# Attention on one core: the loop over pairs of heads written out, constants in place of counts in registers

## The chip, the core and the metric

The kernel runs on one core of a Trainium2 chip. The metric is the device time of one execution in microseconds. The core has TensorE (PE, matmuls; PEld its weight loads), VectorE (DVE), ScalarE (ACT), GpSimd (POOL) and SyncE (SP), which here issues all transfers. Each engine has its own stream of instructions, and they meet at semaphores.

## The reference

The input x is 2 x 64 x 48 x 512, that is two images of S = 3072 tokens with 512 channels. It computes:

```
g   = group norm of x over 32 groups of 16 channels
qkv = g @ w_qkv                            (8 heads of 64)
a   = softmax(q @ k.T / 8 + row_tab[rel. row] + col_tab[rel. column])
out = x + (a @ v) @ w_out
```

The bias of a pair of tokens hangs on the head and on the difference of their rows and of their columns alone.

## The kernel before

**Three stages.** The first (to some 445 us) computes the norm and the projections of q, k and v, as high and low parts, and stores them in DRAM. The second is the attention. The third multiplies by w_out in 12 tiles of 512 tokens and adds x.

**The attention's order.** It goes through 8 heads (h), in each through HG = 12 groups of 512 queries (gg; six of each image), in each through NP = 12 pairs of key tiles, taken two by two in NK = 6 steps (k). So there are 96 groups, G = 12 h + gg. Every engine walks the same three loops in a function of its own called `head`, and what it does in which step is written out by hand:

- TensorE (lines 676 to 694): the approximate scores for the row maxima of a later unit (`max_unit`, line 594), the scores of the pairs of step k (`scores`, lines 628 to 644), the products with v of the step before (`products`, line 658), and once a group, in step 3, the sums over keys (`key_sums`, line 668).
- ScalarE (815 to 834): the exponentials of the pairs (`exp`, line 784, into a ring of PT = 8 buffers pT), once a group a copy of the output and, in step 2, a copy of half of acc (`copy_acc`, line 810), which waits for GpSimd's last add of the group before; and in groups 1 to 7 of heads 0 to 6 the bias table of the next head (line 788).
- GpSimd (888 to 896): it sums the exponentials over the pairs, 11 adds a group of 128 x 1024 elements (`add_pair`, line 882), into acc_p and the last one into acc. From head 1 on it has nothing else.
- VectorE (1078 to 1095): for each of 12 units a group a maximum over scores plus bias (`max_unit`, line 1016), and once a group the add of the two halves of acc (`add_halves`, 1039), the reciprocals (1046), the join and the normalisation of the output.
- SyncE (441 to 511): the loads of q, k, v, bias rows, the row of maxima (`set_max_row`, 403), and the stores of the output.

**What binds the engines.** An exponential waits for its scores (`pair_filled`), and for the buffer of pT to be read by TensorE (`pair_used`) and by GpSimd (`pool_added`) eight pairs before. `copy_acc` waits for `pool_added`, `add_halves` for `copy_acc`, and what follows on VectorE, the maxima for which TensorE waits before it overwrites their banks, comes behind it in order. `add_pair` waits for the exponential and for its own add before, since that wrote what it reads:

```python
                pool.wait_ge(exp_done, NP * G + s + 1)
                wait(pool, pool_added, ADDS * G + s - 1)
```

(lines 873 and 874; `wait`, lines 262 to 265, is a helper that leaves out waits for 0 or less.) The last add of a group waits for `acc_halved` too (line 878).

**The loop.** `over_heads` (lines 275 to 281) calls `head` for head 0 with constants, then in a loop of three turns for two heads each, in which h and so G are values of a register, then for head 7 with constants. Each engine runs this loop for itself, with no meeting at its end. In it a count to wait for, such as ADDS * G + s - 1, is worked out by register operations of the engine's sequencer. VectorE's `max_unit` in all heads counts its units in a register of its own (`unit_reg`, lines 904, 905 and 1012), waits for `stats_step` (1013), and waits for `unit_filled` against that register (1014).

Of the kernel before, what the change touches and what calls it, by code (L numbers as in the profile page):

```python
# [13 lines left out]
HEADS, D = 8, 64  # L14
# [12 lines left out]
NU = GT * NCB  # L27
# [73 lines left out]
def pair_buffer(gg, s):  # L101
    return (NP * gg + s) % PT
# [7 lines left out]
def attention_kernel(nc, xT, w_qkv, w_out, row_win, col_win, row_pairs, col_pairs, less_pairs, neg_lo,  # L110
                     onehots, avg_in, outT):
    with ExitStack() as ctx:  # L112
# [3 lines left out]
        def sem(name):  # L116
            return ctx.enter_context(nc.semaphore(name))
# [80 lines left out]
        stats_step = sem("stats_step")  # L198
# [30 lines left out]
        unit_filled = sem("unit_filled")  # L229
# [32 lines left out]
        def wait(eng, s, value):  # L262

            if not (isinstance(value, int) and value <= 0):
                eng.wait_ge(s, value)
# [6 lines left out]
                if n == 0 and between:  # L272
                    between()

        def over_heads(eng, head):

            head(0, 0, True, False)
            with eng.Fori(0, HEADS // 2 - 1) as i:
                head(2 * i + 1, 1, False, False)
                head(2 * i + 2, 0, False, False)  # L280
            head(HEADS - 1, 1, False, True)

        def unit_at(gg, k, i):


            return divmod(gg * NU + 2 * k + i + LEAD, NU)
# [14 lines left out]
        def _(sp):  # L301
# [104 lines left out]
            def store_o(h, gg):  # L406

                sp.wait_ge(o_normed, 2 * (HG * h + gg + 1))
                head, b, g = h + gg // HG, gg // NG % B, gg % NG
                sp.dma_start(o_dram[b, bass.ds(head, 1), :, g * GQ:(g + 1) * GQ].rearrange("h d n -> (h d) n"), o_norm[:]  # L410
                             ).then_inc(o_stored, 16)
# [29 lines left out]
            def head(h, odd, first, last):  # L441
                for gg in range(HG):
# [63 lines left out]
                    if reload:  # L506
# [3 lines left out]
                        sp.wait_ge(pair_filled, NP * (G + 1))  # L510
                        load_k(nh, nb, BLOCKS[gg][2])

            over_heads(sp, head)
            store_o(HEADS - 1, HG - 2)

            sp.wait_ge(pair_filled, NP * NGROUPS)
# [2 lines left out]
            for n in range(NT3):  # L519
# [7 lines left out]
                i = n // 2 + 2  # L527
# [10 lines left out]
        def _(pe):  # L538
# [137 lines left out]
            def head(h, odd, first, last):  # L676
                for gg in range(HG):
                    G = HG * h + gg
                    for k in range(NK):
# [13 lines left out]
                        if k == SUM_BATCH and not (first and gg == 0):  # L693
                            key_sums(h, gg - 1)

            over_heads(pe, head)
            products(HEADS - 1, HG - 1, NP - 2)
            products(HEADS - 1, HG - 1, NP - 1)

# [21 lines left out]
        def _(act):  # L721
# [77 lines left out]
            def stage_o(h, gg):  # L799
                G = HG * h + gg  # L800
                act.wait_ge(pair_used, NP * (G + 1))
                wait(act, o_joined, G)
                nc.scalar.activation(o_stage[:], ps_o[D:128], ACT.Copy).then_inc(o_staged, 1)
# [29 lines left out]
                            if not last:  # L833
                                bias_column(1 - odd, d, j)

            over_heads(act, head)
            stage_o(HEADS - 1, HG - 1)
            high_o(1)
            copy_acc(HEADS - 1, HG - 1)
# [3 lines left out]
        @block.gpsimd  # L843
        def _(pool):
            for q in range(ROW_PAIRS * ROW_PARTS):
                p, part = divmod(q, ROW_PARTS)
                row, col, less = (pair_t[:, p % 2, i:j] for i, j in ((0, WR), (WR, WR + CB), (WR + CB, WR + 2 * CB)))
                if part == 0:
                    pool.wait_ge(pair_in[p % 2], 48 * (p // 2 + 1))
                    nc.gpsimd.tensor_tensor(col, col, less, ALU.subtract).then_inc(cols_less, 1)  # L850
                    pool.wait_ge(cols_less, p + 1)
                wait(pool, rows_ready, q)
                nc.gpsimd.tensor_tensor(  # L853
                    piece_sum.rearrange("p (u j) -> p u j", j=CB),
                    row[:, part * UP:(part + 1) * UP].unsqueeze(2).to_broadcast([128, UP, CB]),
                    col.unsqueeze(1).to_broadcast([128, UP, CB]), ALU.add).then_inc(rows_summed, 1)

            projection_over(pool)
            nc.gpsimd.memset(ones[:], 1.0).then_inc(ones_set, 1)

            def build_bias(d):

                pool.wait_ge(bias_in, 32)
                nc.gpsimd.tensor_tensor(
                    bias[:, 0, d, :].rearrange("p (u j) -> p u j", j=CB),
                    row_t[:].unsqueeze(2).to_broadcast([128, UR, CB]),
                    col_t[:, d, :].unsqueeze(1).to_broadcast([128, UR, CB]), ALU.add
                ).then_inc(bias_ready, CB)

            def add_pair(h, gg, s):  # L870

                G = HG * h + gg
                pool.wait_ge(exp_done, NP * G + s + 1)
                wait(pool, pool_added, ADDS * G + s - 1)
                src = acc_p[:] if s > 1 else pT[:, pair_buffer(gg, 0)]
                if s == NP - 1:

                    wait(pool, acc_halved, G)
                    dst = acc
                else:  # L880
                    dst = acc_p
                nc.gpsimd.tensor_tensor(dst[:], src, pT[:, pair_buffer(gg, s)], ALU.add).then_inc(pool_added, 1)  # L882

            for d in BIAS_ORDER:
                build_bias(d)
            pool.wait_ge(onehots_set, 1)

            def head(h, odd, first, last):
                for gg in range(HG):
                    for k in range(NK):  # L890

                        for n in range(2 * k - 2, 2 * k):
                            if n > 0:
                                add_pair(h, gg, n)
                            elif n < 0 and not (first and gg == 0):
                                add_pair(h, gg - 1, NP + n)

            over_heads(pool, head)
            for n in (NP - 2, NP - 1):
                add_pair(HEADS - 1, HG - 1, n)  # L900

        @block.vector
        def _(dve):
            unit_reg = dve.alloc_register("units")
            dve.reg_mov(unit_reg, 0)
            for s, value in ((proj_done, PROJ0), (lo_done, LO0), (v_done, V0),
                             *((q, QKST0) for q in qk_stored), *((q, VST0) for q in v_stored)):
                dve.sem_inc(s, value)
# [94 lines left out]
            def max_unit(h, odd, gl, u, banks, early=False):  # L1003

                G, t, c = HG * h + gl, u // NCB, u % NCB
                tile = gl % NG * GT + t
                cb, a = tile // NA, tile % NA
                if early and gl == 0 and t == 0:
                    dve.wait_ge(bias_ready, CB * (c + 1))
                elif gl % HG < NG and gl % 2 == 0 and u == 0:  # L1010
                    dve.wait_ge(bias_ready, CB * (ND * (h + gl // HG) + NCB + cb))
                dve.reg_add(unit_reg, unit_reg, 1)
                dve.wait_ge(stats_step, 3)
                dve.wait_ge(unit_filled, unit_reg)
                row = (IMG_H - TR - TR * a) * CB
                nc.vector.tensor_tensor_reduce(  # L1016
                    out=junk[:, c, :], in0=banks.rearrange("p a n -> p (a n)"),
                    in1=bias[:, (odd + gl // HG) % 2, cb - c + NCB - 1, row:row + KU], scale=1.0, scalar=LOWEST,
                    op0=ALU.add, op1=ALU.max, accum_out=maxes[:, gl % 2, t, c:c + 1]).then_inc(unit_maxed, 1)
                if c == NCB - 1:  # L1020
                    dve.wait_ge(unit_maxed, NU * G + u + 1)
                    if t == 0:

                        wait(dve, max_row_in[gl % 2], 16 * GT * (HG // 2 * h + gl // 2))
                    nc.vector.tensor_reduce(neg_max[:, gl % 2, t:t + 1], maxes[:, gl % 2, t, :],
                                            mybir.AxisListType.X, ALU.max, negate=True).then_inc(max_ready, 1)
# [51 lines left out]
            def head(h, odd, first, last):  # L1078
                for gg in range(HG):
                    for k in range(NK):  # L1080
                        for i in range(2):
                            gl, u = unit_at(gg, k, i)
                            if not (last and gl >= HG):
                                max_unit(h, odd, gl, u, ps_max)
                            if (k, i) == (0, 0) and not (first and gg < 2):
                                normalise(h, gg - 2)
                            if (k, i) == (1, 0) and not (first and gg == 0):
                                join_o(h, gg - 1)
                            if (k, i) == (HALF_BATCH, 0) and not (first and gg == 0):
                                add_halves(h, gg - 1)  # L1090
                            if k >= INV_BATCH and i == 0 and not (first and gg == 0):
                                invert(h, gg - 1, k - INV_BATCH)
                            if last and (gg, k, i) == (HG - 1, COPY_BATCH, 1):
                                dve.wait_ge(unit_maxed, NU * NGROUPS)
                                low_o(0)

            over_heads(dve, head)
            normalise(HEADS - 1, HG - 2)
            join_o(HEADS - 1, HG - 1)
            low_o(1)  # L1100
# [69 lines left out]
```

## Time and profile before

| what | us |
|---|---|
| median of 3 runs | 3251.94 (3251.72 to 3252.86) |
| the profiled execution, its own time | 3253.56 |
| its span, first to last instruction | 3251.8 |
| TensorE busy | 3136.3 (96%) |
| GpSimd busy | 2619.3 (81%) |
| VectorE busy | 2111.3 (65%) |
| ScalarE busy | 1748.8 (54%) |

The granted clock of TensorE was 0.991 of full over the span. Rows name an engine, a line of the kernel, an operation and its tiles (out<-in). A "q" behind an engine means its sequencer: branches, register operations, waits and the issue of transfers, which aren't counted as busy. A wait is put down to the instruction that released it by the profile; "issue" is idle time in which the engine waited for nothing that the profile shows.

### The profile page before, as it was taken

Reading aid. Unit: us, or ns where it says so; the run is one execution under the profiler, and the core shown is the slowest. Engines: PE = TensorE matmul, PEld = TensorE weight load, DVE = VectorE, ACT = ScalarE, POOL = GpSimd, SP = SyncE. Lnnn points to the kernel's source line nnn. Section 1 sums busy time; section 2 is a strip of 40 time slices with the busy share of each in tenths; the row PEclk is TensorE's granted clock in tenths of the full one; section 3 lists DMA queues with packets and bytes.
Section 4 is the critical chain, followed back from the end, with each engine's and each line's share of the span. In section 5 each row is a group of like instructions: output and inputs, shape, how many; then the busy total and the mean of one; then the engine's idle time right before and its main releaser. Section 6 shows DMA issues by size and latency. Waiting matters only on the chain. (4 is left out here: it accounts for less than half of the span.)

```text
span 3251.8 us, 62349 instructions
## 1 busy us (share of the span) xinstructions
PE 3136.3 (96%) x21128; PEld 1966.1 (60%) x21128; DVE 2111.3 (65%) x3643; ACT 1748.8 (54%) x2163; POOL 2619.3 (81%) x1166
## 2 busy tenths in 40 slices
PE   4999969999999999999999999999999999999989
PEld 3888845555555555555555555555555555555567
DVE  6444435777777777776777777767777777766544
ACT  2333315764676467645764676457646764444421
POOL 0222228999999999999999999999999999999930
PEclk9999979999999999999999999999999999999999
DMA  5888881121212121212121212121212121312146
GB/s 222 226 226 226 234 201 28 34 52 45 59 34 52 45 59 34 52 45 61 34 52 45 59 34 52 45 61 33 53 45 59 34 52 45 109 33 63 38 162 230
DMA packets 269597, 266.10 MB, mean 82 GB/s; under 512 B 179920, under 2 KB 190288, under 8 KB 267728
## 3 DMA queue, kind: packets, MB, share of 16 engines
q1 hardware_dynamic: 269264, 261.91, 29.4%
q8 instruction: 179, 2.93, 0.4%
q14 instruction: 154, 1.26, 0.1%
HBM read 153.09 MB, written 108.53 MB: 80 GB/s over the span
## 5 line engine op out<-in xcount | busy, mean ns | idle before, releaser
L882 POOL TENSOR_TENSOR acc_p<-acc_p,pT 128x1024 f32<-128x1024 f32 x864 | 2063.4, 2388 | 83.8 <-ACT pT L784 2.4
L1016 DVE CUSTOM_DVE_ANT_0 junk<-ps,bias 128x1024 bf16<-128x1024 f32 x1152 | 1409.5, 1224 | 740.7 <-PE ps L594 726.7
L784 ACT ACTIVATE pT<-ps 128x1024 f32<-128x1024 f32 x1152 | 1125.4, 1029 | 839.6 <-PE ps L639 820.9
L658 PE MATMUL ps<-pT,v_sb 128*64 128x512 f32 x4608 | 1115.8, 605 | 0.0
L639 PE MATMUL ps<-q_rows,rows 63*128 63x256 f32 x4608 | 917.2, 279 | 0.0
L628 PE MATMUL ps<-q_hi,k_st 64*128 64x512 f32 x2304 | 908.6, 394 | 8.2 <-DMA q_rows<-neg_max 7.6
L630 PE MATMUL ps<-q_hi,k_st 64*128 64x512 f32 x2304 | 911.9, 396 | 0.0
L632 PE MATMUL ps<-q_rows,k_st 64*128 64x512 f32 x2304 | 897.9, 390 | 0.0
L639 PEld LDWEIGHTS ps<-q_rows,rows 63*128 63x128 f32 x4608 | 863.8, 187 | 14.7
L594 PEld LDWEIGHTS ps<-k_max,q_hi 64*128 64x128 f32 x2304 | 299.5, 185 | 479.7 <-DVE maxes L1016 394.0
L594 PE MATMUL ps<-k_max,q_hi 64*128 64x512 f32 x2304 | 538.3, 448 | 40.8 <-DMA k_max<-k_scratch 19.0
L658 PEld LDWEIGHTS ps<-pT,v_sb 128*64 128x64 f32 x4608 | 279.5, 136 | 471.7 <-issue 333.0
L628 PEld LDWEIGHTS ps<-q_hi,k_st 64*128 64x128 f32 x2304 | 426.1, 185 | 78.7 <-issue 11.1
L632 PEld LDWEIGHTS ps<-q_rows,k_st 64*128 64x128 f32 x2304 | 426.7, 185 | 24.3
L630 PEld LDWEIGHTS ps<-q_hi,k_st 64*128 64x128 f32 x2304 | 428.3, 186 | 0.0
L788 ACT ACTIVATE bias<-row_t,col_t 128x120 bf16<-128x120 f32 x560 | 375.2, 918 | 0.0
L853 POOL TENSOR_TENSOR piece_sum<-pair_t 128x448 f32<-128x448 f32 x80 | 76.2, 952 | 279.0 <-DVE pieces L992 278.9
L882 POOL TENSOR_TENSOR acc_p<-pT 128x1024 f32<-128x1024 f32 x96 | 229.2, 2387 | 32.3 <-ACT pT L784 23.4
L882 POOL TENSOR_TENSOR acc<-acc_p,pT 128x1024 f32<-128x1024 f32 x96 | 228.4, 2379 | 8.8
L1046 DVE RECIPROCAL ps<-ps 128x128 f32<-128x128 f32 x192 | 184.2, 960 | 1.2 <-PE ps L668 1.2
L576 PE MATMUL ps<-x_hi,w_hi 128*128 128x512 f32 x384 | 150.8, 393 | 8.2 <-DVE x_lo L965 7.9
L576 PE MATMUL ps<-x_lo,w_hi 128*128 128x512 f32 x384 | 150.5, 392 | 0.0
(67 smaller groups left out, 2096.2 us busy)
## 6 DMA issues: line engine op xcount, KB each, us to landing
q_scratch<-qk_stage SPq DMA_DIRECT2D x96, 256.0 KB, 4.0
k_scratch<-qk_stage SPq DMA_DIRECT2D x96, 256.0 KB, 4.2
q_hi<-q_scratch SPq DMA_DIRECT2D x192, 128.0 KB, 2.8
k_st<-k_scratch SPq DMA_DIRECT2D x48, 512.0 KB, 3.9
rows_scratch<-pieces SPq DMA_DIRECT2D x80, 224.0 KB, 4.1
rows<-rows_scratch SPq DMA_DIRECT2D x40, 448.0 KB, 4.9
x_sb<-in_xT SPq DMA_DIRECT2D x8, 1536.0 KB, 10.6
v_scratch<-v_stage SPq DMA_DIRECT2D x48, 256.0 KB, 4.0
```

The costliest lines, as they stand in the source:

```text
L576: mm = nc.tensor.matmul(bank, lhs, rhs, start=(k == 0), stop=(k == len(steps) - 1))
L594: mm = nc.tensor.matmul(banks[:, half, :], q_hi[at, gl % 3, t * 128:(t + 1) * 128], k_max[at, gl // NG % B, c, :], start=True, stop=True)
L628: nc.tensor.matmul(ps[:, up, :], k_hi, q_hi[0:D, q_at, :], start=i < 2, stop=False, skip_group_check=True)
L630: nc.tensor.matmul(ps[:, low, :], k_lo, q_hi[D:128, q_at, :], start=i < 2, stop=False, skip_group_check=True)
L632: mm = nc.tensor.matmul(ps[:, up, :], k_hi, q_rows[0:D, par, :], start=False, stop=i >= 2, skip_group_check=True)
L639: mm = nc.tensor.matmul(ps[:, low, qb * n:(qb + 1) * n], rows[D:KB, c_low - g // 2 + NCB - 1, row * CB:row * CB + 128], q_rows[D:KB, par, ...
L658: mm = nc.tensor.matmul(ps_o[half * D:(half + 1) * D, :], v_sb[:, j, :], pT[:, pair_buffer(at, s), half, :], start=(s == 0), stop=(s == NP ...
L784: nc.scalar.activation(pT[:, pair_buffer(gg, s)], ps[:, bank:bank + 2, :], ACT.Exp).then_inc(exp_done, 1)
L788: nc.scalar.activation(bias[:, odd, d, :].rearrange("p (u j) -> p u j", j=CB)[:, :, j], row_t[:], ACT.Identity, bias=col_t[:, d, j:j + 1]) ...
L882: nc.gpsimd.tensor_tensor(dst[:], src, pT[:, pair_buffer(gg, s)], ALU.add).then_inc(pool_added, 1)
L1016: nc.vector.tensor_tensor_reduce(out=junk[:, c, :], in0=banks.rearrange("p a n -> p (a n)"), in1=bias[:, (odd + gl // HG) % 2, cb - c + NC ...
L1046: nc.vector.reciprocal(ps_inv[:, at], ps_x[:, at]).then_inc(inv_ready, 1)
```

## The change

`over_heads` no longer makes a loop: it calls `head` eight times with a constant h, and all five engines use it so. The adds, matmuls and transfers, their order and what they wait for stay the same; every count is now a constant. VectorE's own count of units goes, and with it the wait for `stats_step`, and the wait for `unit_filled` takes the constant NU * G + u + 1 (NU = 12).

```diff
--- before.py
+++ after.py
@@ -272,13 +272,10 @@
                 if n == 0 and between:
                     between()
 
-        def over_heads(eng, head):
-
-            head(0, 0, True, False)
-            with eng.Fori(0, HEADS // 2 - 1) as i:
-                head(2 * i + 1, 1, False, False)
-                head(2 * i + 2, 0, False, False)
-            head(HEADS - 1, 1, False, True)
+        def over_heads(head):
+
+            for h in range(HEADS):
+                head(h, h % 2, h == 0, h == HEADS - 1)
 
         def unit_at(gg, k, i):
 
@@ -510,7 +507,7 @@
                         sp.wait_ge(pair_filled, NP * (G + 1))
                         load_k(nh, nb, BLOCKS[gg][2])
 
-            over_heads(sp, head)
+            over_heads(head)
             store_o(HEADS - 1, HG - 2)
 
             sp.wait_ge(pair_filled, NP * NGROUPS)
@@ -693,7 +690,7 @@
                         if k == SUM_BATCH and not (first and gg == 0):
                             key_sums(h, gg - 1)
 
-            over_heads(pe, head)
+            over_heads(head)
             products(HEADS - 1, HG - 1, NP - 2)
             products(HEADS - 1, HG - 1, NP - 1)
 
@@ -833,7 +830,7 @@
                             if not last:
                                 bias_column(1 - odd, d, j)
 
-            over_heads(act, head)
+            over_heads(head)
             stage_o(HEADS - 1, HG - 1)
             high_o(1)
             copy_acc(HEADS - 1, HG - 1)
@@ -895,14 +892,12 @@
                             elif n < 0 and not (first and gg == 0):
                                 add_pair(h, gg - 1, NP + n)
 
-            over_heads(pool, head)
+            over_heads(head)
             for n in (NP - 2, NP - 1):
                 add_pair(HEADS - 1, HG - 1, n)
 
         @block.vector
         def _(dve):
-            unit_reg = dve.alloc_register("units")
-            dve.reg_mov(unit_reg, 0)
             for s, value in ((proj_done, PROJ0), (lo_done, LO0), (v_done, V0),
                              *((q, QKST0) for q in qk_stored), *((q, VST0) for q in v_stored)):
                 dve.sem_inc(s, value)
@@ -1009,9 +1004,7 @@
                     dve.wait_ge(bias_ready, CB * (c + 1))
                 elif gl % HG < NG and gl % 2 == 0 and u == 0:
                     dve.wait_ge(bias_ready, CB * (ND * (h + gl // HG) + NCB + cb))
-                dve.reg_add(unit_reg, unit_reg, 1)
-                dve.wait_ge(stats_step, 3)
-                dve.wait_ge(unit_filled, unit_reg)
+                dve.wait_ge(unit_filled, NU * G + u + 1)
                 row = (IMG_H - TR - TR * a) * CB
                 nc.vector.tensor_tensor_reduce(
                     out=junk[:, c, :], in0=banks.rearrange("p a n -> p (a n)"),
@@ -1094,7 +1087,7 @@
                                 dve.wait_ge(unit_maxed, NU * NGROUPS)
                                 low_o(0)
 
-            over_heads(dve, head)
+            over_heads(head)
             normalise(HEADS - 1, HG - 2)
             join_o(HEADS - 1, HG - 1)
             low_o(1)

```

## Rows read from the trace of the kernel before

**Rows 1.** Part 1 of the page: busy us, share of the span, instructions.

```profile
PE 3136.3 (96%) x21128; PEld 1966.1 (60%) x21128; DVE 2111.3 (65%) x3643; ACT 1748.8 (54%) x2163; POOL 2619.3 (81%) x1166
```

**Rows 2.** Closing adds of line 882, GpSimd: count, durations, first and last start (head 0, loop, head 7).

```profile
L882 POOL TENSOR_TENSOR acc<-acc_p,pT x11: 2365/2387/2400, 524.1 to 802.0; 128x1024 f32<-128x1024 f32 x11
...
L882 POOL TENSOR_TENSOR acc<-acc_p,pT x73: 2358/2381/2392, 829.7 to 2781.6; 128x1024 f32<-128x1024 f32 x73
...
L882 POOL TENSOR_TENSOR acc<-acc_p,pT x10: 2384/2387/2393, 2809.3 to 3059.1; 128x1024 f32<-128x1024 f32 x10
```

**Rows 3.** A group's adds but first and last: busy, mean ns, idle; head 0, heads 1-2, head 7.

```profile
L882 POOL TENSOR_TENSOR acc_p<-acc_p,pT 128x1024 f32<-128x1024 f32 x80 | 190.7, 2383 | 11.5
...
L882 POOL TENSOR_TENSOR acc_p<-acc_p,pT 128x1024 f32<-128x1024 f32 x180 | 429.2, 2385 | 14.1
...
L882 POOL TENSOR_TENSOR acc_p<-acc_p,pT 128x1024 f32<-128x1024 f32 x91 | 216.7, 2381 | 13.0
```

**Rows 4.** Line 265 on GpSimd's sequencer: head 0 (560 to 805), heads 1 and 2 (900 to 1442).

```profile
L265 POOLq EVENT_SEMAPHORE  x97: 17/17/2450, 561.9 to 804.4; - x97
...
L265 POOLq ALU_OP  x219: 32/32/35, 901.1 to 1440.5; - x110
L265 POOLq EVENT_SEMAPHORE  x20: 17/17/17, 908.6 to 1423.3; - x20
```

**Rows 5.** GpSimd's timeline about one add of head 0, and line 265 there.

```profile
693.44 2.39 POOL L882 TENSOR_TENSOR acc_p<-pT 128x1024 f32<-128x1024 f32 x1
695.97 2.41 POOL L882 TENSOR_TENSOR acc_p<-acc_p,pT 128x1024 f32<-128x1024 f32 x1
...
L265 POOLq EVENT_SEMAPHORE  x1: 17/17/17, 695.9 to 695.9; - x1
```

**Rows 6.** Line 668 on TensorE, four matmuls a group: head 0, heads 1 and 2, head 7.

```profile
L668 PE MATMUL ps<-acc_h,ones x40: 379/379/379, 538.7 to 781.3; 128*64 128x256 f32 x40
...
L668 PE MATMUL ps<-acc_h,ones x80: 379/379/379, 916.3 to 1430.5; 128*64 128x256 f32 x80
...
L668 PE MATMUL ps<-acc_h,ones x40: 379/379/431, 2813.9 to 3063.2; 128*64 128x256 f32 x40
```

**Rows 7.** Timeline: a group's last exponentials and GpSimd's closing add, groups 0 and 93.

```profile
518.73 1.94 ACT L784 ACTIVATE pT<-ps 128x1024 f32<-128x1024 f32 x2 [2.48 <-PE ps L639]
...
524.14 2.37 POOL L882 TENSOR_TENSOR acc<-acc_p,pT 128x1024 f32<-128x1024 f32 x1
...
3042.74 1.94 ACT L784 ACTIVATE pT<-ps 128x1024 f32<-128x1024 f32 x2 [2.48 <-PE ps L639]
...
3059.09 2.39 POOL L882 TENSOR_TENSOR acc<-acc_p,pT 128x1024 f32<-128x1024 f32 x1
```

**Rows 8.** Waits (us in total, times, longest): head 0, heads 1 and 2, head 7.

```profile
ACT ps L810 <- POOL acc L882: 3.5, 3, 2.0
...
ACT ps L810 <- POOL acc L882: 49.9, 20, 2.9
...
ACT ps L810 <- POOL acc L882: 34.5, 10, 3.6
```

**Rows 9.** The chain that ended last: its piece on GpSimd (start us, us, what).

```profile
3118.40 2.38 POOLq L112
```

**Rows 10.** TensorE's branches, and the idle time behind the first on TensorE and GpSimd.

```profile
L278 PEldq COMPARE_BRANCH  x3: 83/4460/4533, 1464.3 to 2767.1; - x3
...
1469.04 0.50 PE L594 MATMUL ps<-k_max,q_hi 64*128 64x512 f32 x2 [2.35 <-issue]
...
1478.07 2.38 POOL L882 TENSOR_TENSOR acc_p<-acc_p,pT 128x1024 f32<-128x1024 f32 x1 [0.84 <-ACT pT L784]
```

**Rows 11.** VectorE's register additions of line 1012; TensorE's waits for VectorE over the span.

```profile
L1012 DVEq ALU_OP  x1149: 40/40/52, 461.4 to 3064.8; - x192
...
PE ps L594 <- DVE maxes L1016: 17.1, 31, 3.0
```

**Rows 12.** A window: us, busy of PE, PEld, DVE, ACT, POOL, clock, DMA share, GB/s.

```profile
600.00:700.00 100.00, 100.00 (x726) 58.66 (x726) 71.28 (x128) 75.70 (x99) 94.45 (x40) 1.00 0.22 54
```

## The prediction

> **What bounds the kernel now.** The page of the profile says TensorE: it is busy 96% of the span, GpSimd 81%, VectorE 65%, ScalarE 54% [rows 1]. That is an average over stages. The edit touches the attention, which is most of the span, and there I read GpSimd's own rows first, because it does the same add (acc_p plus a pair of pT) eleven times in each group of 512 queries and nothing else.
>
> The start times of the adds that close a group (the ones that write acc) give GpSimd's period. In head 0, written out with constants: (802.0 - 524.1) / 10 = 27.79 us. In the six heads of the loop: (2781.6 - 829.7) / 72 = 27.11 us. In head 7, written out again: (3059.1 - 2809.3) / 9 = 27.76 us [rows 2]. So the two heads that already have the form that the change gives to all run 0.65 to 0.68 us a group slower on this engine than those in registers. The adds themselves last much the same, 2383, 2385 and 2381 ns; what differs is the idle time between them: 11.5 us over 80 adds is 144 ns in head 0, 14.1 us over 180 is 78 ns in the loop, 13.0 us over 91 is 143 ns in head 7 [rows 3]. Eleven times 65 ns is 0.72 us, about the difference of the periods.
>
> Why: an add waits for the exponential of its pair (line 873) and, through the helper of line 265, for GpSimd's own previous add (line 874, since it reads what that wrote). In head 0 there are 97 separate semaphore instructions at line 265 for 98 adds. In the loop there are 20 for 220, one a group (the wait for acc_halved); the rest are register operations [rows 4]. One place shows the order: an add of head 0 runs 693.44 to 695.83, the separate wait passes at 695.9, and the next add starts at 695.97 [rows 5]. My reading: with constants the wait for its own previous add is an instruction that the sequencer has to get past before it hands on the next add; with registers that wait rides on the add.
>
> Does that period reach the end? TensorE's period, from the matmuls of line 668 (four a group, the last about 0.2 us after the first), is (781.3 - 538.7 - 0.2) / 9 = 26.93 us in head 0, 27.05 in heads 1 and 2, and (3063.2 - 2813.9 - 0.2) / 9 = 27.68 in head 7 [rows 6]. In head 0 TensorE runs ahead, by 0.86 us a group. How far it may, two engines' rows show: the closing add starts 3.5 us after the group's last exponential in group 0 (518.73 + 1.94, against 524.14), 14.4 us in group 93, in head 7 (3042.74 + 1.94, against 3059.09) [rows 7]. There it ends: ScalarE's copy of acc waits 34.5 us over 10 groups for GpSimd in head 7, against 3.5 us in head 0 [rows 8]; VectorE's add of the halves waits for that copy (line 1037), and TensorE for the maxima queued behind the add. TensorE is then held to GpSimd's pace. At the end of the attention the chain of what ended last goes through GpSimd's last add (its drain at 3118.40 is the first piece of length [rows 9]), and what follows to the end of the span is the output projection, about 131 us. GpSimd's adds, one behind the other, set when that tail starts.
>
> **The change part by part.** GpSimd, heads 1 to 6. 72 periods go from 27.11 to a written-out head's. With head 0's 27.79: 72 x 27.79 = 2000.9 us in place of 1951.9, **+49.0 us**. With head 7's 27.76: 1998.7, +46.8. Counted otherwise, 792 adds by 65.4 ns is +51.8. I take head 0's, since heads 1 to 6 also build the next head's table on ScalarE and load its tensors, which head 7 doesn't; the other two are the bounds.
>
> The loop's own instructions. There are two backward branches (the third falls through). On TensorE such a branch takes 4.5 us, and the array idles 2.35 us behind the first. GpSimd idles 0.84 us a little after its own. The view puts that down to ScalarE's pT, but ScalarE is 10 us and more ahead there, so I take it to be GpSimd's sequencer [rows 7, 10]. Less the usual 0.08, twice, that is 1.5 us on the path. It lies inside the 1951.9, so it is already netted in the +49.0. TensorE's stalls are hidden by its lead over GpSimd [rows 7]. If that cover were gone they would cost 4.7 us.
>
> The runtime page of the Trainium skill (Runtime: NRT & Kernel Launch, section Instruction fetch mechanics) says that a taken branch to a target outside the fetched window stalls until it is fetched, and that this is a reason to prefer full unrolling. The traces' 4.5 us branches agree; as a rule it speaks for a faster kernel, and by it alone the sum would be about -1.5 us on GpSimd's path where the rows give +49.0.
>
> TensorE, ScalarE and SyncE lose their register operations and get constants, as in head 0: TensorE, not held there, runs a group in 26.93 us against 27.05 [rows 6]. That is between 0 and 72 x 0.12 = 8.6 us in its favour, and worth nothing at the end while GpSimd needs 27.79. What is late next is GpSimd's add, and TensorE stands idle for the difference of 0.86 us a group once its lead is used: from group 13 or so ((14.4 - 3.5) / 0.86), not from head 7.
>
> VectorE is the one engine whose head 0 changes too: its 1,149 register additions of 40 ns go, and TensorE is idle behind VectorE only 17.1 us in 31 waits [rows 11]. Nothing of that is on GpSimd's path except in the first 14 units, before any exponential: at most 14 x 0.04 = 0.6 us. I count nothing and keep -0.6 for the range. No DMA is added or dropped, no queue reordered, no wait put in front of another: SyncE's transfers stay where they were.
>
> The sum: +49.0 - 0 = +49.0 us. The profiled execution has a span of 3251.8 and its own time is 3253.56 us, 1.6 above the median of the runs, 3251.94. I add to the median: 3300.9 us.
>
> **The rivals.**
> No change: the added heads keep the loop's order of waits on GpSimd (that the two waits are placed otherwise would then hang on something else in heads 0 and 7 than on their constants), so the period stays 27.1 and only the branches' 1.5 us go: 3250.4 us. This is also what the rule on branches gives. Against it: 97 of the 98 adds read in head 0 have the wait apart, from source that is the same for all heads [rows 4]. Chance 0.05.
>
> Faster: TensorE sets the end, as its 96% suggest, and gets back its two stalls and up to 0.12 us a group: 4.7 + 8.6 = 13.3 us, 3238.6 us. This decides only if GpSimd's period falls under 26.93, that is if the idle time between adds is under 26.93 / 11 - 2.384 = 0.064 us; both forms are above, 78 and 144 ns [rows 3]. Chance 0.02.
>
> Slower still: the hold comes now in groups in which ScalarE builds the table as well, which head 7 never shows. ScalarE is 75.7% busy in such a stretch of head 0 [rows 12], 21.0 us of 27.79, and waits 3.45 us a group when held [rows 8], 24.5 together. If it couldn't keep up (it decides once 3.3 us more a group are lost), exponentials would come late, the lead of 14.4 us would run down and GpSimd would wait for pT. At 1 us in each of the 7 groups a head that build, 6 heads, that is +42: 3343 us. Against it: in the loop's groups the copy already waited 49.9 us in 20 groups, and GpSimd's adds kept their 78 ns [rows 3, 8]. Chance 0.04.
>
> **How the numbers follow.** Mine has 0.89. Its bounds are +46.8 - 0.6 and +51.8, so 3298.1 to 3303.7; runs differ by 1 us, and add times by some ns between stretches (5 ns over 792 adds is 4 us), so 3294 to 3306. That leaves the three rivals out, 0.11. What a measurement of this kernel can tell from no change is 0.2%, 6.5 us: faster 0.02, within 0.05, slower 0.93.
>
> **What would show it.** Right: no branch rows; GpSimd's closing adds 27.76 to 27.8 us apart in all heads; idle time of about 143 ns before each of 1,056 adds, with one separate semaphore instruction each; TensorE's line 668 at 26.93 us to about group 13 and then at GpSimd's period, with idle time at line 594 in every group put down to VectorE; ScalarE's copy waiting near 3.45 us a group where the loop has 2.5; GpSimd's drain near 3167 us and what follows unchanged. Wrong: adds still 78 ns apart in heads 1 to 6 (then the first rival), idle time on GpSimd before adds that ends with pT (the third), or closing adds 27.79 us apart with an end that does not move, which would mean that GpSimd never set it.

## The result

The changed kernel takes 3298.16 us (median of 4 runs, 3296.49 to 3299.55), the kernel before 3251.83 us beside it: 1.0139 times as long, with a 95% interval of 1.0124 to 1.0154, or 46.3 us. Forecast were 3300.9 us and a range of 3294 to 3306.

**The profile after.** The closing adds of the kernel after (line 882 is now 879; count, durations, first and last start) in head 0, in heads 1 to 6, in head 7:

```profile
L879 POOL TENSOR_TENSOR acc<-acc_p,pT x11: 2368/2387/2403, 520.3 to 798.3; 128x1024 f32<-128x1024 f32 x11
...
L879 POOL TENSOR_TENSOR acc<-acc_p,pT x72: 2379/2390/2396, 826.1 to 2798.6; 128x1024 f32<-128x1024 f32 x72
...
L879 POOL TENSOR_TENSOR acc<-acc_p,pT x10: 2381/2388/2396, 2854.2 to 3104.1; 128x1024 f32<-128x1024 f32 x10
```

(798.3 - 520.3) / 10 = 27.80 us, (2798.6 - 826.1) / 71 = 27.78, (3104.1 - 2854.2) / 9 = 27.77. Heads 1 to 6, at 27.11 before [rows 2], now have the pace of the other two. The middle adds and their idle time in heads 1 and 2, and GpSimd's sequencer there:

```profile
L879 POOL TENSOR_TENSOR acc_p<-acc_p,pT 128x1024 f32<-128x1024 f32 x175 | 417.2, 2384 | 25.1
...
L265 POOLq EVENT_SEMAPHORE  x214: 17/17/2429, 901.8 to 1439.8; - x107
```

25.1 us over 175 adds is 143 ns, where the loop had 78 [rows 3]; there are 214 separate waits, about one an add, where there were 20 [rows 4], and no register operations. The adds themselves last 2384 ns, as before. TensorE's line 668 is now 665; in head 0, then in heads 1 and 2, and what held it, VectorE's add of the halves and ScalarE's copy in heads 1 and 2 (us, times, longest):

```profile
L665 PE MATMUL ps<-acc_h,ones x44: 379/379/379, 534.9 to 804.4; 128*64 128x256 f32 x44
...
L665 PE MATMUL ps<-acc_h,ones x80: 379/379/430, 913.5 to 1441.4; 128*64 128x256 f32 x80
...
ACT ps L807 <- POOL acc L879: 65.8, 20, 3.6
DVE acc_h L1032 <- ACT ps L807: 30.4, 20, 1.8
PE ps L591 <- DVE maxes L1009: 6.9, 19, 0.5
```

TensorE runs a group in (804.4 - 534.9 - 0.2) / 10 = 26.93 us in head 0 and in (1441.4 - 913.5 - 0.2) / 19 = 27.77 us in heads 1 and 2, where it had 27.05 [rows 6]: held, by then, to GpSimd's pace. ScalarE's copy waits 65.8 / 20 = 3.3 us a group for GpSimd's closing add, where it waited 2.5 [rows 8]; the add of the halves waits for that copy, and TensorE for the maxima behind it, as the prediction had it. The chain of waits at the end of the attention, and the first adds of all groups (line 879 after, line 882 before, over the whole span), with the last chain's matmuls of before:

```profile
3163.39 2.38 POOLq L112
3165.80 0.61 ACT ps L807
3172.15 122.41 PE ps L713 x528
...
L879 POOL TENSOR_TENSOR acc_p<-pT x96: 2345/2369/2402, 494.5 to 3134.3; 128x1024 f32<-128x1024 f32 x96
...
L882 POOL TENSOR_TENSOR acc_p<-pT x96: 2347/2388/2410, 498.3 to 3089.3; 128x1024 f32<-128x1024 f32 x96
...
3127.16 121.38 PE ps L716 x528
```

The chain is the one of before [rows 9], 45 us later. The whole difference of the two spans, 3297.8 - 3251.8 = 46.0 us, is told by three stretches. From the first add to the end of the last: 494.5 to 3165.8 against 498.3 to 3120.8, 2671.3 against 2622.5, +48.8. Before the first add: -3.8. After the last: 132.0 against 131.0, +1.0; all of it is in the 528 matmuls of the output projection, 122.41 us against 121.38. In the 5 us before them TensorE was busy for 1.1 us, and for 0.7 in the kernel before; in their first 8 us its granted clock was 0.67 of full against 0.81: it was at 1.2 GHz for a longer part of them before it rose to 2.4.

### The profile page after: what moved, and what is told of

Its sections match the earlier page's. It is cut to its first block and busy times, and to the rows that moved or that the text cites. A ratio compares the mean times of both kernels' runs of the same rounds, so it can differ in the third digit from the quotient of the medians.

```text
span 3297.8 us, 54314 instructions
## 1 busy us (share of the span) xinstructions
PE 3160.4 (96%) x21128; PEld 1970.4 (60%) x21128; DVE 2105.7 (64%) x3643; ACT 1745.1 (53%) x2163; POOL 2618.6 (79%) x1166
## 5 line engine op out<-in xcount | busy, mean ns | idle before, releaser
L807 ACT ACTIVATE ps<-acc 128x512 f32<-128x512 f32 x96 | 57.8, 602 | 292.2 <-POOL acc L879 292.2
```

## The experiments

Times are medians beside runs of the kernel before on the same chip; in each case the ratio to it has its 95% interval.

**GpSimd alone back in the loop** (the changed kernel; the other engines stay written out):

```diff
-            over_heads(head)            # GpSimd's
+            in_loop(pool, head)         # the loop of before
```

> The changed kernel with GpSimd alone going through the loop in registers again; the other four engines stay written out. If the cost is the place of GpSimd's two waits (my theory): idle time of 78 ns before its adds in heads 1 to 6, closing adds 27.10 us apart there, two branch stalls of 0.6 to 0.8 us, the time back at the kernel before or slightly under it, 3247 to 3253 us. If the cost is in being written out on another engine (more code to fetch, TensorE's or ScalarE's waits): it stays near 3298 us, with GpSimd waiting for pT.

3250.44 us, ratio 0.9994 (0.9984 to 1.0003). Its middle adds in heads 1 and 2, and a timeline of GpSimd about the first branch:

```profile
L887 POOL TENSOR_TENSOR acc_p<-acc_p,pT 128x1024 f32<-128x1024 f32 x180 | 429.3, 2385 | 14.1
...
1476.31 2.37 POOL L887 TENSOR_TENSOR acc_p<-acc_p,pT 128x1024 f32<-128x1024 f32 x1 [0.51 <-POOL acc_p L887]
```

14.1 us over 180 adds, 78 ns: putting one engine of five back gives the whole 46 us back. The other four, with constants and without branches, are worth 1.3 us together, which the interval doesn't tell from nothing. The idle time of 0.51 us behind GpSimd's branch stays, although no other engine branches: it is GpSimd's own, as the prediction took it to be, and doesn't come from ScalarE.

**GpSimd alone written out** (the kernel before; the others keep the loop):

```diff
-            over_heads(pool, head)
+            written_out(head)           # eight calls with constants
```

> The kernel before with GpSimd alone written out; the other four engines keep the loop and their two branches. My theory: 143 ns before every add, 27.78 us a group in all heads, 3297 to 3302 us, with TensorE's two stalls of 2.3 us still there and hidden. The rival: it stays near 3252 us.

3299.82 us, ratio 1.0148 (1.0131 to 1.0165). Middle adds in heads 1 and 2, and TensorE at a branch:

```profile
L887 POOL TENSOR_TENSOR acc_p<-acc_p,pT 128x1024 f32<-128x1024 f32 x176 | 419.9, 2386 | 25.2
...
1482.93 0.50 PE L599 MATMUL ps<-k_max,q_hi 64*128 64x512 f32 x2 [2.53 <-issue]
```

25.2 us over 176 adds, 143 ns. The edit of GpSimd's stream is enough for all of the loss, and TensorE's stall of 2.5 us, still there, costs nothing.

**The two waits in the other order** (the changed kernel):

```diff
-                pool.wait_ge(exp_done, NP * G + s + 1)
                 wait(pool, pool_added, ADDS * G + s - 1)
+                pool.wait_ge(exp_done, NP * G + s + 1)
```

> The changed kernel, all written out, with the two waits ahead of GpSimd's add in the other order, so that the wait for its own add before should ride on the add and the one for the exponential stands apart. My theory: 78 ns before every add in all eight heads, 27.1 us a group for 96 groups: 96 x 0.67 = 64 us under the changed kernel, 3230 to 3238 us, unless TensorE with its 26.93 us a group holds it a little above. If constants or the missing register operations themselves cost the time, whatever the order: 3298 us.

3233.69 us, ratio 0.9945 (0.9929 to 0.9962); in a second set of runs 3232.99 us, ratio 0.9944 (0.9931 to 0.9958). It beats both kernels. The adds in heads 1 and 2, and the closing adds over all but one group:

```profile
L879 POOL TENSOR_TENSOR acc_p<-acc_p,pT 128x1024 f32<-128x1024 f32 x180 | 429.3, 2385 | 14.1
...
L879 POOL TENSOR_TENSOR acc<-acc_p,pT x95: 2355/2387/2409, 518.7 to 3065.5; 128x1024 f32<-128x1024 f32 x95
```

78 ns before each add, with constants everywhere, and (3065.5 - 518.7) / 94 = 27.09 us a group. The separate semaphore instructions have changed lines. In the changed kernel they stood at line 265, the wait for GpSimd's own add (214 in heads 1 and 2, above); now line 871, the wait for the exponential, has them, one an add (two adds of head 0, 693 to 697 us):

```profile
L871 POOLq EVENT_SEMAPHORE  x2: 17/17/17, 693.7 to 696.2; - x2
```

In heads 1 and 2 line 871 has 199 of them and line 265 only 20, ahead of the closing adds, which wait for `acc_halved` too. The trace also records which semaphore each instruction waits for. In the changed kernel the separate instruction waits for `pool_added` and the add for the exponential; here it is the other way about. So of two waits with constants, the one that stands first in the source rides on the add and the other becomes an instruction ahead of it. Neither order changes what is waited for. The wait for the exponential has long been met by then (no wait for pT shows in these heads), and the 17 ns instruction adds nothing to the 78 ns; the wait for GpSimd's own add before never has been.

**VectorE's register back** (the changed kernel):

```diff
+            unit_reg = dve.alloc_register("units")
+            dve.reg_mov(unit_reg, 0)
...
-                dve.wait_ge(unit_filled, NU * G + u + 1)
+                dve.reg_add(unit_reg, unit_reg, 1)
+                dve.wait_ge(stats_step, 3)
+                dve.wait_ge(unit_filled, unit_reg)
```

> The changed kernel with VectorE's own count in a register back (addition, the wait for stats_step, the wait against the register). My theory: GpSimd's period is untouched, at 27.78 us a group; only the 14 units ahead of the first exponential take some 0.06 us each longer, 3298 to 3300 us. If VectorE's count matters in the held groups, where TensorE waits for VectorE's maxima: 3305 us or more.

3299.54 us, ratio 1.0144 (1.0127 to 1.0161): 1.4 us over the changed kernel, inside both intervals. VectorE's part of the edit is worth nothing that can be told.

**The wait for the exponential on every other add** (the changed kernel):

```diff
-                pool.wait_ge(exp_done, NP * G + s + 1)
+                if s == 1 or s % 2 == 0:
+                    pool.wait_ge(exp_done, NP * G + s + (1 if s == 1 else 2))
```

> The changed kernel with the wait for the exponential placed on every other add alone (it waits for two pairs at once); the adds of s = 3, 5, 7, 9 and 11 have only the wait for GpSimd's own add before. My theory: those five show 78 ns of idle time before them, with constants, the other six keep 143; 4 x 64 + 55 ns = 0.31 us a group less, 30 us in all, 3265 to 3271 us. If constants as such cost the 64 ns: no difference, 3298 us.

3269.90 us, ratio 1.0057 (1.0040 to 1.0073): 28.3 us under the changed kernel, where 0.31 x 96 = 30 were expected. The middle adds and the closing ones in heads 1 and 2:

```profile
L880 POOL TENSOR_TENSOR acc_p<-acc_p,pT 128x1024 f32<-128x1024 f32 x177 | 422.1, 2385 | 20.5 <-POOL acc_p L880 0.4
L880 POOL TENSOR_TENSOR acc<-acc_p,pT 128x1024 f32<-128x1024 f32 x20 | 47.8, 2391 | 1.6
```

The middle adds average 20.5 / 177 = 116 ns, between the two values, and the closing add, now with its own-add wait riding on it, 1.6 / 20 = 80 ns, where it had 2.7 / 20 = 135 in the changed kernel. So an add with constants isn't slow; one with a separate own-add wait ahead of it is.

**One add nearly taken out** (the changed kernel; the add of s = 5 works on 16 columns a half, so pair 5 is left out of most denominators):

```diff
+                if s == 5:
+                    nc.gpsimd.tensor_tensor(acc_p[:, :, 0:16], acc_p[:, :, 0:16], pT[:, pair_buffer(gg, s), :, 0:16],
+                                            ALU.add).then_inc(pool_added, 1)
+                    return
```

> The changed kernel with the add of s = 5 done on 16 columns a half in place of 512, which leaves pair 5 out of most denominators. GpSimd then needs some 25.6 us a group and is no bound. My theory: TensorE runs at its own 26.93 us a group in all heads, GpSimd waits for pT and ends 3 to 4 us behind the last exponential instead of 14: 3298 - 83 x 0.84 - 10 = 3218, 3212 to 3224 us. If TensorE was held by anything else in the changed kernel (its own waits in constants, VectorE's or ScalarE's order), its period stays near 27.8 us and the time falls by the 10 us alone, 3288 us.

3217.31 us, ratio 0.9896 (0.9880 to 0.9913). TensorE's line 665 in heads 1 to 6, GpSimd's adds in heads 1 and 2, and the start of the answer on the chain that ended last:

```profile
L665 PE MATMUL ps<-acc_h,ones x296: 379/379/379, 829.9 to 2796.2; 128*64 128x256 f32 x148
...
L883 POOL TENSOR_TENSOR acc_p<-acc_p,pT 128x1024 f32<-128x1024 f32 x161 | 384.2, 2386 | 48.4 <-ACT pT L781 31.2
...
by line: PE ps L655 33.3%; PE ps L625 15.3%; PE ps L573 12.3%; PE ps L591 11.6%; PE ps L629 8.6%; PE ps L636 8.5%; PE ps L713 4.1%; PE ps L627 1.5%; PE ps L665 1.3%; DMA v_stage<-in_w_qkv 0.6%; SPq L373 0.4%; DVE w_lo L925 0.2%; issue 0.2%;
```

x296 is 74 groups: (2796.2 - 829.9 - 0.2) / 73 = 26.93 us a group, GpSimd idles 31.2 us in front of pT, and TensorE's matmuls are over 96% of the chain. So in the changed kernel nothing but GpSimd's pace held TensorE, and 3217 us is about what is left to gain at GpSimd.

**The waits swapped in the kernel before** (loop and registers kept):

```diff
-                pool.wait_ge(exp_done, NP * G + s + 1)
                 wait(pool, pool_added, ADDS * G + s - 1)
+                pool.wait_ge(exp_done, NP * G + s + 1)
```

> The kernel before, loop and registers kept, with the two waits ahead of GpSimd's add in the other order. In the loop the wait for its own add before then stands on a register operation ahead of the add, in heads 0 and 7 it rides on the add. My theory, that the order decides and not the registers: heads 0 and 7 at 78 ns (-16 us), heads 1 to 6 at 143 ns or some tens more (+49 to +75 us), 3283 to 3312 us. If registers are what makes the adds follow sooner: heads 1 to 6 stay at 78 ns, and the time is 3252 or, with heads 0 and 7 gained, 3236 us.

3304.90 us, ratio 1.0163 (1.0146 to 1.0180). The middle adds of head 0, of heads 1 and 2, and a timeline in head 1:

```profile
L882 POOL TENSOR_TENSOR acc_p<-acc_p,pT 128x1024 f32<-128x1024 f32 x82 | 195.3, 2382 | 6.4
...
L882 POOL TENSOR_TENSOR acc_p<-acc_p,pT 128x1024 f32<-128x1024 f32 x172 | 410.0, 2384 | 27.8 <-POOL acc_p L882 24.2 <-ACT pT L784 3.6
...
1002.00 2.39 POOL L882 TENSOR_TENSOR acc_p<-acc_p,pT 128x1024 f32<-128x1024 f32 x1 [0.16 <-POOL acc_p L882]
```

Head 0, with constants, is now at 6.4 / 82 = 78 ns, and the loop, with registers, at 27.8 / 172 = 162. The same two lines of source have changed places in both. The trace's record of the add at 1002.00 shows the form: the add before it ends at 1001.85; a register operation of line 874, which carries the wait for that add (`pool_added`), starts at 1001.88, another of line 265 at 1001.98, and the add itself, which carries the wait for the exponential, at 1002.00. In the loop of the kernel before, the add itself carries the wait for `pool_added`, and a register operation the one for the exponential. It is the order that decides, and constants and registers come out of it with opposite signs because with registers the later wait is the one that rides on the add.

**The best order in the loop too** (the kernel before, swapped in heads 0 and 7 alone):

```diff
+                if isinstance(G, int):
+                    wait(pool, pool_added, ADDS * G + s - 1)
                 pool.wait_ge(exp_done, NP * G + s + 1)
-                wait(pool, pool_added, ADDS * G + s - 1)
+                if not isinstance(G, int):
+                    wait(pool, pool_added, ADDS * G + s - 1)
```

> The kernel before, loop kept, with the two waits swapped in heads 0 and 7 alone, where the counts are constants. My theory: 78 ns before every add of all heads, as in the written-out kernel with swapped waits, but with the loop's two branches on every engine: 3252 - 24 x 0.68 = 3236 us, 1 to 3 us above that kernel (3233.7), which is all that writing out is worth here. If writing out is worth more, for example by TensorE's 26.93 us in place of 26.97 to 27.05: 3240 us or more.

> The changed kernel with swapped waits once more, beside the loop with the best order on the same chip: 3230 to 3237 us, 1 to 3 us under it.

3238.34 us (3235.38 to 3241.27), ratio 0.9961 (0.9948 to 0.9975), against 3232.99 (3231.40 to 3234.68) and 0.9944 (0.9931 to 0.9958) for the written-out kernel with swapped waits on the same chip. The medians are 5.4 us apart where 1 to 3 were expected. The two ranges of runs don't meet, but the intervals of the ratios overlap. GpSimd's timeline behind the second branch and in the group after it:

```profile
2117.57 2.37 POOL L885 TENSOR_TENSOR acc_p<-acc_p,pT 128x1024 f32<-128x1024 f32 x1 [0.64 <-POOL acc_p L885]
2125.14 2.38 POOL L885 TENSOR_TENSOR acc_p<-acc_p,pT 128x1024 f32<-128x1024 f32 x1 [0.27 <-ACT pT L784]
...
2152.51 4.85 POOL L885 TENSOR_TENSOR acc_p<-acc_p,pT 128x1024 f32<-128x1024 f32 x2 [0.37 <-ACT pT L784]
```

GpSimd stalls at its own two branches, by 0.95 us and 0.64, and behind the second it also waits 0.27 and 0.37 us for pT: with GpSimd at 27.1 us a group in head 0 too, TensorE has less lead there, and its stall is no longer wholly covered. Less the usual 0.08 each that is 1.9 us, of which the waits for pT are 0.5. The two profiled executions are 3.7 us apart (spans of 3233.6 and 3229.9). From the first closing add to the last it is 1.5 us (520.4 to 3099.3 against 518.2 to 3095.6), near what the branches and those two waits cost; the other 2.2 have passed by the first closing add, and the stretch after the last is equal. So in these two profiles writing out all engines is worth 1.5 us of the attention. What makes up the rest of the 5.4 is not shown.

## Why the prediction was right

**The bound.** That GpSimd's adds and not TensorE set the end is shown from both sides: GpSimd's stream alone gives or takes the 46 us, and with one add short TensorE's 26.93 us a group sets the time.

**The mechanism.** 143 ns before an add where the wait for its own predecessor is a separate instruction, 78 where it rides: shown with constants both ways and mixed within one group; with registers 78 where it rides and 162 where it stands on a register operation.

**The term.** +49.0 us for 72 periods. Measured, 72 periods of 27.78 are 2000.3 us in place of 1951.9, +48.4; from the first add to the end of the last it is +48.8. I took head 0's 27.79 over head 7's 27.76 because of the table building; heads 1 to 6 came out at 27.78, between the two. The bounds, +46.8 and +51.8, held. One reading inside it was a little high: the prediction took the stall of 0.84 us at GpSimd's first branch for both, 1.5 us in all; the second is 0.65, which makes 1.3. As it was netted in the 1951.9, the sum doesn't change.

**What I counted at nothing.** The stretch before the first add became 3.8 us shorter and the last 1.0 longer (the clock, above), which makes most of the difference between the forecast and the result; so GpSimd's drain began at 3163.4 us and not near 3167, and what follows it wasn't quite unchanged. Of the 3.8 us, VectorE's first 14 units, where I kept 0.6, have 0.9: line 1016 of before and line 1009 of after, first and last start,

```profile
L1016 DVE CUSTOM_DVE_ANT_0 junk<-ps,bias x14: 1218/1221/1226, 465.4 to 482.2; 128x1024 bf16<-128x1024 f32 x14
...
L1009 DVE CUSTOM_DVE_ANT_0 junk<-ps,bias x14: 1214/1220/1225, 463.2 to 479.0; 128x1024 bf16<-128x1024 f32 x14
```

16.82 and 15.88 us, unrounded. Of the rest, 2.3 us lie ahead of the first of these units and 0.6 behind the last. The profiles of all the kernels part by VectorE's register, not by the loop:

| | with the register (5 profiles) | without (6) |
|---|---|---|
| first unit starts, us | 464.2 to 465.5 | 462.4 to 463.7 |
| 14 units, first to last start, us | 16.8 to 17.7 | 15.9 to 16.6 |
| first add starts, us | 495.0 to 498.3 | 492.1 to 496.1 |

The means of the last line are 496.1 and 493.8 us, so some 2 us of the 3.8 seem to go with the register; the profile of before was the latest of all. Why the first unit, ahead of which the register is only set to 0, should start earlier without it isn't shown.

**The hold.** TensorE at 26.93 us in head 0, in heads 1 and 2 at GpSimd's pace: as forecast. The hold sets in with the 13th period. The idle time before line 591 is 6.9 us in 19 waits, 0.36 us a group, though TensorE is held by 0.84 us a group. Most of the rest isn't idle time in the profile: in 900 to 1442 us TensorE counts as busy for 533.6 us with 3828 matmuls, 139.4 ns each, where the kernel before has 541.6 us with 3934, 137.7 ns each. ScalarE's copy waits 3.3 us a group and not 3.45.

**The rivals.** No change: out, the wait stands apart in every head. Faster: out, but near at hand, since the swapped order comes down to 3233 us with the same 78 ns that the prediction said weren't enough for TensorE to be the bound; GpSimd still is, by 0.16 us a group. Slower still: out; behind 540 us GpSimd waited for pT at no add, although ScalarE builds the tables in held groups.

The loop's taken branches idle TensorE by 2.1 to 2.5 us each and GpSimd by 0.5 to 1.0, over the profiles that have them; on TensorE's sequencer such a branch takes 4.5 us and the third, which falls through, 83 ns [rows 10]. The Trainium skill (Runtime: NRT & Kernel Launch, section Instruction fetch mechanics) says that a taken branch out of the fetched window stalls until its target is fetched, and gives this as a reason to unroll. These rows agree that taken branches stall; that it is the fetch, no run here shows. By what they cost, the time would have fallen by 1.3 us; it rose by 46.3, because the same edit moved a wait.

## What to carry to other kernels

Ask of each wait whether it will have been met when the sequencer comes to it. One that never is, an engine's wait for its own instruction before, should ride on the instruction itself, and which of several does so can hang on their order in the source and on whether the count is a constant; look at the idle time between equal instructions in a stretch of either form. An engine that is busy 81% of the span can be the bound of a stage in which another shows 100%, and the lead that one has over the other tells which sets the pace. Where a kernel already holds the form that a change will spread, its rows are the best forecast.

## What was not expected

The loop's form is not the cheaper one for the instruction queues: the page's two instruction queues moved 179 + 154 packets before and 167 + 90 after, although the written-out program is longer as a text; fewer instructions are executed in it, 54,314 against 62,349, as the register operations fell away.

With registers the bad order costs more than with constants, 162 ns against 143 in the mean; a register operation of 32 ns stands between the wait and the add in the one, nothing in the other.
